# Second quantised matmul of a transformer block: int16 quantising, a two-row bias, one wide scaling with the residual on VectorE

## The diff under test

The quantised h goes to an int16 tile (the write rounds), seven slices of a block on ScalarE and one on VectorE; VectorE then clamps four slices at once from int16 to bfloat16. The first matmul's input is quantised in the same way. The bias row is split into two float32r rows inside a block of 64 rows, so that the matmul that adds it is a float32r one of 64 rows. VectorE scales all four banks with one instruction, adds the result to x itself, and takes the statistics in the same turn. TensorE waits for half a block of quantised slices at a time, and for one scaling of a block.

```diff
-MD = 3
-PACT = 5
+MD = 1
+        xqi = big[:, 2048:4096].bitcast(I16).rearrange("p (t d) -> p t d", t=NT)
+        hqi = r4[:].bitcast(I16).rearrange("p (m t) -> p m t", m=FC)
+        bqhl = w1eh[0:2 * QD, 1, F // 2:F // 2 + D]
@@ TensorE
                 for m in ms:
-                    if m < PACT:
-                        pe.wait_ge(c_hqd, PACT * blk + m + 1)
-                    else:
-                        pe.wait_ge(c_hqa, (FC - PACT) * blk + m - PACT + 1)
+                    if m % (FC // 2) == 0:
+                        pe.wait_ge(c_hq, done(c_hq, 2 * blk + 2 * m // FC + 1))
                     for j in range(TPB):
-                        if m == 0:
-                            pe.wait_ge(c_mul, done(c_mul, TPB * blk + j + 1 - TPB))
+                        if m == 0 and j == 0:
+                            pe.wait_ge(c_mul, done(c_mul, blk))
                 for j in range(TPB):
-                    mm(bank(4 + j, D), ones_sb[0:1, :], bqrow[0:1, :], start=False, stop=True,
+                    mm(bank(4 + j, D), ones_sb[0:2 * QD, :].bitcast(F32R), bqhl, start=False, stop=True,
                        skip_group_check=True).then_inc(c_mm, 1)
@@ ScalarE
-                nc.scalar.activation(xb, xb, ACT.Copy, bias=RN, scale=sc[:, 3:4]).then_inc(b_rn, 1)
+                nc.scalar.activation(xqi[:, TPB * blk:TPB * (blk + 1), :], xb, ACT.Copy, scale=sc[:, 3:4]).then_inc(b_rn, 1)
                 for m in range(MD, FC):
-                    h = hid[:, m, bass.ds(TB * blk, TB)]
-                    nc.scalar.activation(h, h, ACT.Copy, bias=RN, scale=sc2[:, m:m + 1]).then_inc(c_rn, 1)
-                act.wait_ge(c_mm, done(c_mm, TPB * (blk - 1)))
-                for m in range(PACT, FC):
-                    act.wait_ge(c_rn, (FC - MD) * blk + m - MD + 1)
-                    nc.scalar.activation(hq[:, bass.ds(blk % 2, 1), m, :], hid[:, m, bass.ds(TB * blk, TB)], ACT.Relu,
-                                         bias=rn_c[:]).then_inc(c_hqa, 1)
+                    if m in (MD, FC // 2):
+                        act.wait_ge(c_hq, done(c_hq, 2 * (blk - 1) + 2 * m // FC + 1))
+                    nc.scalar.activation(hqi[:, m, :], hid[:, m, bass.ds(TB * blk, TB)], ACT.Copy,
+                                         scale=sc2[:, m:m + 1]).then_inc(c_rn, 1)
@@ GpSimd
-                pool.wait_ge(c_mul, done(c_mul, TPB * blk + TPB))
-                nc.gpsimd.tensor_tensor(x_sb[:, tiles(blk, 0, TPB), :], x_sb[:, tiles(blk, 0, TPB), :], ymul[:],
-                                        ALU.add).then_inc(c_x2, 1)
                 norm_rstd(pool, LN[2], blk)
@@ VectorE
-                nc.vector.tensor_scalar(xq[:, xb, :], xn1[:, xb, :], -RN, 0.0, ALU.add, ALU.max).then_inc(b_xq, 1)
+                nc.vector.tensor_scalar(xq[:, xb, :], xqi[:, xb, :], 0.0, None, ALU.max).then_inc(b_xq, 1)
-                nc.vector.tensor_scalar(xb, xb, sc[:, 3:4], RN, ALU.mult, ALU.add).then_inc(b_rnd, 1)
+                nc.vector.tensor_scalar(xqi[:, xb, :], xn1[:, xb, :], sc[:, 3:4], None, ALU.mult).then_inc(b_rnd, 1)
             def quantised(blk):
+                dve.wait_ge(c_hq, done(c_hq, 2 * (blk - 1) + 1))
                 for m in range(MD):
-                    h = hid[:, m, bass.ds(TB * blk, TB)]
-                    nc.vector.tensor_scalar(h, h, sc2[:, m:m + 1], RN, ALU.mult, ALU.add).then_inc(c_rnd, 1)
+                    nc.vector.tensor_scalar(hqi[:, m, :], hid[:, m, bass.ds(TB * blk, TB)], sc2[:, m:m + 1], None,
+                                            ALU.mult).then_inc(c_rnd, 1)
                 dve.wait_ge(c_mm, done(c_mm, TPB * (blk - 1)))
-                for m in range(PACT):
-                    if m < MD:
-                        dve.wait_ge(c_rnd, MD * blk + m + 1)
-                    else:
-                        dve.wait_ge(c_rn, (FC - MD) * blk + m - MD + 1)
-                    nc.vector.tensor_scalar(hq[:, bass.ds(blk % 2, 1), m, :], hid[:, m, bass.ds(TB * blk, TB)], -RN, 0.0,
-                                            ALU.add, ALU.max).then_inc(c_hqd, 1)
+                dve.wait_ge(c_rnd, MD * blk + MD)
+                for h in range(2):
+                    dve.wait_ge(c_rn, (FC - MD) * blk + FC // 2 * (h + 1) - MD)
+                    ms = slice(FC // 2 * h, FC // 2 * (h + 1))
+                    nc.vector.tensor_scalar(hq[:, bass.ds(blk % 2, 1), ms, :], hqi[:, ms, :].unsqueeze(1), 0.0, None,
+                                            ALU.max).then_inc(c_hq, 1)
             def scaled(blk):
                 dve.wait_ge(c_x2, done(c_x2, blk))
-                for j in range(TPB):
-                    dve.wait_ge(c_mm, done(c_mm, TPB * blk + j + 1))
-                    nc.vector.tensor_tensor(ymul[:, j, :], ps[:, 4 + j, 0:D], sw2row[:], ALU.mult).then_inc(c_mul, 1)
+                dve.wait_ge(c_mm, done(c_mm, TPB * blk + TPB))
+                nc.vector.tensor_tensor(ymul[:], ps[:, 4:4 + TPB, 0:D],
+                                        sw2row[:].unsqueeze(1).broadcast_to((P, TPB, D)), ALU.mult).then_inc(c_mul, 1)
+                dve.wait_ge(c_mul, done(c_mul, blk + 1))
+                nc.vector.tensor_tensor(x_sb[:, tiles(blk, 0, TPB), :], x_sb[:, tiles(blk, 0, TPB), :], ymul[:],
+                                        ALU.add).then_inc(c_x2, 1)
-            nc.vector.tensor_scalar(bqrow[:], bqrow[:], -RN, None, ALU.add).then_inc(s_row_ok, 1)
+            link(nc.vector.tensor_scalar(bqrow[:], bqrow[:], -RN, None, ALU.add))
+            nc.vector.memset(bqhl.bitcast(F32), 0.0).then_inc(row_zero, 1)
+            dve.wait_ge(row_zero, 1)
+            nc.vector.tensor_copy(bqhl[0:1, :], bqrow[0:1, :]).then_inc(row_hi, 1)
+            dve.wait_ge(row_hi, 1)
+            nc.vector.tensor_tensor(bqhl[QD:QD + 1, :], bqrow[0:1, :], bqhl[0:1, :].bitcast(F32), ALU.subtract
+                                    ).then_inc(s_row_ok, 1)
             quantised(1)
             scaled(0)
+            stats2(0)
             with dve.Fori(1, NBLK - 1) as blk:
                 quantised(blk + 1)
-                stats2(blk - 1)
                 scaled(blk)
+                stats2(blk)
             for j in range(TPB):
                 xn_lo(j, 0)
-            stats2(NBLK - 2)
             scaled(NBLK - 1)
```

More of the change, by code:

```diff
@@ L26 @@
 I32 = mybir.dt.int32
+I16 = mybir.dt.int16
 U8 = mybir.dt.uint8
@@ L103, in layers_kernel @@
         shift_c = sb("shift_c", [P, 1])
-        rn_c = sb("rn_c", [P, 1])
         ctx_sb = sb("ctx_sb", [P, DC, B * NK])
@@ L238, in layers_kernel @@
         b_mm, b_h = sem("b_mm"), ring("dve", "b_h", 2)
-        c_rn, c_rnd, c_hqa, c_hqd, c_x2 = sem("c_rn"), sem("c_rnd"), sem("c_hqa"), sem("c_hqd"), ring("pool", "c_x2")
-        c_mm, c_mul = ring("pe", "c_mm", 2 * TPB), ring("dve", "c_mul", TPB)
+        c_rn, c_rnd, c_hq, c_x2 = sem("c_rn"), sem("c_rnd"), ring("dve", "c_hq", 2), ring("dve", "c_x2")
+        c_mm, c_mul = ring("pe", "c_mm", 2 * TPB), ring("dve", "c_mul", 1)
+        row_zero, row_hi = sem("row_zero"), sem("row_hi")
         q_mm, q_hi, q_lo, q_xb = ring("pe", "q_mm"), ring("act", "q_hi", 2), ring("dve", "q_lo", 2), sem("q_xb")
@@ L603, in values @@
                 if blk == 0 and g == 0:
-                    pe.wait_ge(c_mul, done(c_mul, NT))
+                    pe.wait_ge(c_mul, done(c_mul, NBLK))
                 o = 4 + g % 2
@@ L877, in _ @@
                 xn_hi(j, 0)
+            act.wait_ge(c_hq, done(c_hq, 2 * NBLK))
             for g in range(NQ):
@@ L925, in _ @@
             nc.gpsimd.memset(shift_c[:], -SHIFT).then_inc(pool_const, 1)
-            nc.gpsimd.memset(rn_c[:], -RN).then_inc(pool_const, 1)
             nc.gpsimd.memset(mraw[:, 1, :], 0).then_inc(raw_zero, 1)
@@ L1156, in _ @@
             for blk in range(1, NBLK, 2):
-                xb = xn1[:, TPB * blk:TPB * (blk + 1), :]
-                nc.vector.tensor_scalar(xb, xb, sc[:, 3:4], RN, ALU.mult, ALU.add).then_inc(b_rnd, 1)
+                xb = slice(TPB * blk, TPB * (blk + 1))
+                nc.vector.tensor_scalar(xqi[:, xb, :], xn1[:, xb, :], sc[:, 3:4], None, ALU.mult).then_inc(b_rnd, 1)
             dve.wait_ge(w_row, 1)
```

## What the kernel has to compute

```python
def quant_act_uint8(x):
    s = max(max(x), EPS) / 255.0
    return clip(round(x / s), 0.0, 255.0) * s, s
def quant_linear(x, w, b):
    xq, s_in = quant_act_uint8(x)
    wq, s_w = quant_weight_int8_perchannel(w)
    bq = quant_bias_int32(b, s_in, s_w)      # round(b / (s_in*s_w)) * (s_in*s_w)
    return einsum('btd,fd->btf', xq, wq) + bq
h = relu(quant_linear(layernorm(x), w1, b1))     # 2048 x 1024
x = x + quant_linear(h, w2, b2)                  # 2048 x 256
```

## Baseline

| | |
|---|---|
| time, median of 3 | 340.71 us |
| profiled execution | 342.7 us, its span 340.3 us |
| TensorE busy | 297.7 us (87%) |
| VectorE busy | 219.9 us (65%) |
| ScalarE busy | 174.5 us (51%) |
| GpSimd busy | 96.4 us (28%) |
| stretch from 96.5 to 137 us, granted clock of TensorE | 0.54 to 1.00 of full speed |

### Profiler output for the unedited kernel

How to read it: one execution, slowest core, us unless ns; L and a number is a source line. 1 busy time by engine, 2 the same in 40 slices (tenths; PEclk the granted TensorE clock), 3 DMA queues, 4 the chain that set the end, 5 groups by cost and what they waited for, 6 DMA issues and landing times. The chain is left out here.

```text
span 340.3 us, 5332 instructions
## 1 busy us (share of the span) xinstructions
PE 297.7 (87%) x1536; PEld 187.9 (55%) x1538; DVE 219.9 (65%) x512; ACT 174.5 (51%) x328; POOL 96.4 (28%) x139
## 2 busy tenths in 40 slices
PE   4799996868749899889999989996897899999994
PEld 2486664632226577334564545453551687787883
DVE  1779879899988975876666692669855424131315
ACT  1387755621259911683568363745154557555230
POOL 2654967920002444052245220009301001000000
PEclk9979999699969697797999996999599999999999
DMA  7999400000000000000000000000000000010103
GB/s 230 387 284 267 155 1 2 0 0 2 0 2 0 0 2 0 0 0 2 1 0 3 0 2 0 0 2 0 0 0 2 1 0 2 0 63 0 64 0 123
DMA packets 11569, 13.57 MB, mean 40 GB/s; under 512 B 2228, under 2 KB 10548, under 8 KB 11316
## 3 DMA queue, kind: packets, MB, share of 16 engines
q1 hardware_dynamic: 11548, 13.31, 12.5%
HBM read 11.21 MB, written 2.10 MB: 39 GB/s over the span
## 5 line engine op out<-in xcount | busy, mean ns | idle before, releaser
L1275 DVE SCALAR_TENSOR_TENSOR big<-big,mask 128x1024 f32<-128x1024 f32 x40 | 60.6, 1522 | 6.6 <-ACT big L845 6.5
L845 ACT ACTIVATE big<-ps,shift_c 128x1024 f32<-128x1024 f32 x40 | 44.3, 1114 | 15.8 <-PE ps L594 9.5
L313 POOL TENSOR_TENSOR rstd<-ve,mhalf 128x4 f32<-128x4 f32 (+1 forms) x16 | 17.2, 1076 | 118.9 <-DVE ve L307 118.9
L899 ACT ACTIVATE big<-ps,b1e 128x512 fp8e4<-128x512 f32 x32 | 21.9, 686 | 28.7 <-PE ps L689 28.7
L689 PE MATMUL ps<-big_r,w1eh 128*128 128x512 f32 x128 | 36.0, 403 | 0.6 <-DVE big_r L1337 0.6
L594 PE MATMUL ps<-qhl,kha 32*128 32x512 f32 x128 | 28.7, 456 | 0.9 <-ACT big L845 0.6
L689 PEld LDWEIGHTS ps<-big_r,w1eh 128*128 128x128 f32 x128 | 23.2, 188 | 5.3 <-issue 0.8
L851 ACT COPY big<-ps 128x512 f32<-128x512 f32 x16 | 9.4, 587 | 32.4 <-PE ps L609 32.4
L549 PE MATMUL ps<-w2qT,r 128*128 128x256 bf16 x128 | 21.4, 324 | 3.8 <-DVE r L1230 2.7
L332 PE MATMUL ps<-idf,stage 128*128 128x128 f32 x96 | 19.0, 296 | 4.1 <-DVE xnTl L1261 2.2
L606 PE MATMUL ps<-big,vpack 128*128 128x512 f32 x32 | 20.1, 715 | 2.3 <-DVE big L1275 2.3
(11 more groups left out here) (175 smaller groups left out, 610.6 us busy)
## 6 DMA issues: line engine op xcount, KB each, us to landing
x_sb<-x SPq DMA_DIRECT2D x4, 512.0 KB, 6.4
big<-w SPq DMA_DIRECT2D x2, 1024.0 KB, 9.1
out<-r SPq DMA_DIRECT2D x4, 512.0 KB, 2.9
big<-maskT SPq DMA_DIRECT2D x1, 1024.0 KB
big<-w_1T SPq DMA_DIRECT2D x1, 1024.0 KB, 17.3
w1e_sb<-w_1T SPq DMA_DIRECT2D x1, 1024.0 KB, 5.9
big<-maskT SPq DMA_DIRECT2D x4, 208.0 KB
wq_sb<-wq1T SPq DMA_DIRECT2D x1, 512.0 KB, 5.0
```

Of the source, the lines that this page charges most:

```text
L845: nc.scalar.activation(exps[:, u], ps[:, 2 * (u % 2):2 * (u % 2) + 2, :], ACT.Exp, scale=HD ** -0.5, bias=shift_c[:]).then_inc(t_exp, 1)
L899: nc.scalar.activation(h8[:, blk % 2, m, :], ps[:, 2 + m % 4, :], ACT.Relu, bias=b1e[:, m:m + 1], saturate=False).then_inc(f_h8, 1)
L1275: nc.vector.scalar_tensor_tensor(out=exps[:, u], in0=exps[:, u], scalar=CAP, in1=mask[:, k, bass.ds(TB * blk, TB)].unsqueeze(1).broadcast_ ...
```

## Expected

No engine alone set the pace from 97 to 134 us, but a loop of quantising, product and scaling, with VectorE slow in its middle. Gains of about 0.8 and 0.3 us summed to 1.1; predicted 339.6 us, range 337.6 to 341.8.

## On the chip

The edit cost 0.57% of the run time.

The changed kernel takes 343.64 us (median of 20 executions, 340.53 to 346.25), against 341.48 us before (median of 20, 339.14 to 342.97). The ratio is 1.0057 with a 95% interval of 1.0029 to 1.0085, so it is slower by about 0.6%, or 1.95 us. The ratio leaves out executions more than 1.5% above the fastest of their kernel, so it is not quite the quotient of the medians. The profiled execution of the changed kernel took 341.64 us, at the quick end of its scatter, so its span is no longer than the one before and the loss is to be looked for in the stretch itself.

What follows compares the result with a forecast made beforehand.

Steps and rivals of the forecast that it cites:

- a small gain: Whole kernel: faster by over 0.5% had a chance of 0.37, within 0.5% 0.47, slower 0.16.
- the price of that place: Second transposes for the attention: wait for addition and statistics, about 3.9 us behind the third scaling against 1.5 before.
- The slower outcome that the prediction allowed for: Four products: GpSimd blocks casts about 1 us per block and TensorE's clock stays lower; about 343 us, slower's chance 0.16.
- The rest of the sum: Ahead of the attention: last bias matmul near 129.3 against 130.07, about 0.8 us, plus about 0.3 us from input quantising.
- the prediction's 1.1 us of gain: All ahead of the attention: about 0.8 us from the block loop and about 0.3 us from quantising the input.
- the first three scalings: Block loop: ends near 108.3 us (107.4 before), near 115, and near 122 (124.3 before).
- The 0.3 us from the faster quantising of the first product's input: Input quantising: about 0.3 us gained, since its transposes stood behind other products until 67.86.

## Afterwards

### Why the prediction was wrong

Forecast were 339.6 us, in a range of 337.6 to 341.8, and a small gain; measured was 343.64 us, a loss of 0.57%.

**The main cause.** The change put the statistics of the third block on VectorE ahead of the subtractions that free the PSUM banks of the first transposes for the attention. TensorE has further transposes in the middle of the last product, which need these banks, so it stood idle there for 2.39 us. With nothing but these statistics moved behind the subtractions (and the loop over two blocks written out for it), the changed kernel took 338.62 us, with a ratio to the kernel before of 0.9906 (0.9866 to 0.9945), where the change as it was gave 1.0057 (1.0029 to 1.0085). With the loop kept and the statistics of all three blocks moved it took 337.80 us, so writing out the loop is not the gain. That one place is worth 1.5% of the time, about 5 us, and it decides the sign.

**The step that failed: the price of that place.** The prediction named the wait: the second pair of transposes would come 3.9 us behind the third scaling, against 1.5 before, so it charged 2.4 us. The trace has 4.44 us (124.37 to 128.81), and moving the statistics back was worth about 5 us, twice the charge. Of these the traces show 3.06 us directly (from the scale of h to the last bias, 33.38 us against 30.32). The other 2 us are not in this pair of traces, which have the same clock there. A second trace of the changed kernel shows one way to lose them: TensorE, busy for half of the 4.9 us before, ran most of the second half of the product at 1.2 GHz, and product and bias took 4.25 us instead of 2.65. In the first trace the clock did not fall behind the same wait (granted 1.00 from 129.3 to 132 us).

The lists of executions fit in part. The mean granted clock was 0.9347 over the 27 executions of the changed kernel that were compared and 0.9406 over the 19 of the two kernels with late statistics. The difference, twice 0.0059 of 340 us, is 4 us more at the lower clock, which costs at most half of that; this is an estimate from these lists. For the kernel with only the third block's statistics late, whose mean is 0.9386, the same estimate gives at most 1.3 us. Executions of like mean clock also lie apart, by 2.3 us at 0.947 and by 4.2 us at 0.927 to 0.928, so the mean clock alone does not divide the 5 us. With matmuls of no use in all of TensorE's waits, the changed kernel took 341.86 us, but the intervals overlap (0.9988 to 1.0050 and 1.0029 to 1.0085). So a share of the clock in the other 2 us is likely and not settled.

That activity holds the clock up is what the Trainium skill says (TensorE: Matmul & The Clock Gate, section "What's actually happening": "the default state is throttled, and activity releases the throttle"). The second trace agrees, with a granted clock of 0.59 in the 4.2 us behind the wait; the first, with 1.00 behind the same wait, shows that the fall does not come each time.

**The slower outcome that the prediction allowed for** was about 343 us, with a chance of 0.16, on two conditions: that GpSimd's small power operations would block VectorE's casts by about 1 us per block, and that TensorE's clock would stay at its lower level through all four products. Neither came in the two traces of the changed kernel, so as far as these show it is a coincidence that this time lies near the measured one. The casts kept 0.69 us each, and it was GpSimd's operation beside them that took 1.53 us instead of 1.01, off the path. In the first trace of the changed kernel the granted clock was 0.63 in the stretch of the first product (102 to 108 us), 1.00 in that of the second (110 to 115), 0.70 in that of the third (117 to 122.3), and 1.00 in those of the fourth (122 to 128 and 128 to 133).

**The rest of the sum came out near, in part by luck.** Without the 2.4 us for the wait, the prediction's 1.1 us of gain would have been 3.5 us. The kernel without the wait gains 0.94%, which is 3.2 us. Shifted by the 1.69 us by which the scale of h came later in the profiled execution, the first three scalings ended at 108.2, 115.2 and 122.7 us, where 108.3, 115 and 122 had been forecast. Part of this is luck: the forecast was counted from the one trace of the kernel before, whose mean granted clock of 0.923 is low for that kernel, and one of its gains did not come, as the next paragraph tells.

**The 0.3 us from the faster quantising of the first product's input** were expected from the transposes behind it, and did not come. In the changed kernel's first trace the four casts took 2.30 us together instead of 2.92, but the transposes started 12.1 us after a common mark (GpSimd's reciprocal root of the last block) instead of 11.0. In the six traces of the changed kernel and its variants it was 11.1 to 12.1 us. The casts had not set this start: in the trace before, too, TensorE went over from other products to these transposes without idle time (68.07 us). In the changed kernel's first trace four of those products ran at the lower clock for a time and took 1.78 us where they had taken 1.03. With one trace of the kernel before, whether the transposes came later by the change or by the scatter of the executions stays open.

**What stays open.** Why executions of the changed kernel lie between 340.5 and 346.3 us was not traced in the long ones. From the first scores to the end, the one trace of the kernel before has 205.8 us and the six traces of the changed kernel and its variants 203.3 to 204.6; nothing was tried on this.

### What to carry to other kernels

Work that nothing waits for soon, such as statistics, must not stand, in the order of an engine's instructions, ahead of one that frees a PSUM bank which TensorE needs next; one such place can turn a gain of 0.9% into a loss of 0.6%. When a loop is reordered, look at its last turn separately: the same order was harmless in the first two blocks, and cost 5 us where the next stage's first transposes were interleaved. A wait of TensorE is to be priced with what the clock may add behind it, and one trace is not enough to see that: behind the same wait, two traces of one kernel had granted clocks of 1.00 and 0.59.

### What the runs showed of the hardware

- The maximum with zero from int16 to bfloat16 took 0.69 us for 2,048 elements per partition, where the pass from float32 to bfloat16 before the change took 1.75 us for 2,560 (five times 0.35 us). The Trainium skill (VectorE: DVE Perf Modes, section "Side-by-side: where the cycles go for N=2048 bf16") has about 693 ns for 2,048 bfloat16 elements at four a cycle; the trace agrees, with a mean of 692 to 694 ns for int16 in and bfloat16 out.
- Where VectorE's casts and GpSimd's small operations ran beside each other, GpSimd's grew (the power operation took 1.53 us, and 1.01 us later in the same trace) and VectorE's did not, as the changed kernel's timeline shows (VectorE's rounding to int16 starts at 113.67 us and its two clamps at 114.50); the second one, the mean's sign change, took 0.55 us here and 0.20 us where nothing ran beside it:

```profile
113.70 1.53 POOL L316 TENSOR_TENSOR rstd<-ve,mhalf 128x4 f32 x1 [44.64 <-DVE ve L310]
114.50 1.30 DVE L1225 TENSOR_SCALAR r<-r 128x2048 int16 x2 [0.32 <-DVE r L1218]
114.69 0.55 POOL L317 TENSOR_TENSOR nmean<-mv,minus 128x4 f32 x1
```

- The bias as four matmuls of 64 rows in float32r took 0.74 us, where the one-row float32 form took 1.99 us in eight passes, both at 2.4 GHz (granted clock 1.00 from 131.2 to 132 us of the changed kernel's first trace, and from 128.0 to 130.1 us of the trace before).
